# Text feed-forward in three single passes, offsets of the normalisations on ScalarE, and a reordered embedding

### Which function is being tuned?

```python
x = emb[tokens] + pos_enc(S, D)[None, :, :]
...
h = layer_norm(x + attn_out, g1, beta1)
ff = jax.nn.relu(h @ w1.T + b1) @ w2.T + b2     # w1: 1024 x 256
return layer_norm(h + ff, g2, beta2)
...
# layer 0: the normalised sum is added to h; layer 1: the normalised h is normalised again
h = h + _L0_attn_ref(_layernorm(h, axis=-1), ...)    # ends in (hres - mu) / sqrt(var + eps) * ln_g + ln_b
h = h + _L1_attn_ref(_layernorm(h, axis=-1), ...)    # begins with _layernorm(x, gamma, beta)
```

### What was edited?

- The feed-forward splits x, w1, w2 and the hidden blocks into a high and a low part in a rounded float32 type (`F32R`) and multiplies high by high, high by low and low by high, all into one PSUM group. The loop is unrolled over 32 hidden blocks; TensorE runs two blocks of the first product ahead of the second.
- In the normalisations, gamma, beta and the second output's offset move from GpSimd to ScalarE, the diagonals get four buffers instead of two, and the addition to h follows each chunk in the loop.
- Of the scan's four weight subtractions GpSimd keeps one; three are VectorE's.
- The embedding loads text tables first, turns and copies each sequence as it arrives, and does the image patches last.

```diff
+    DIAGS = 4
...
-                if n >= 2:
-                    pool.wait_ge(self.spread, n - 1)
-                to = self.diag[0:r, n % 2, 0, :].rearrange("p (t q) -> p t q", q=r)
+                if n >= self.DIAGS:
+                    pool.wait_ge(self.spread, n - self.DIAGS + 1)
...
-            n = i - 6
-            if n >= 0:
-                self.affine(nc, pool, n, landed)
-
-    def affine(self, nc, pool, n, landed):
+
+    def affine(self, nc, act, n, landed):
         if self.gamma is not None:
             for sem, value in landed if n == 0 else ():
-                pool.wait_ge(sem, value)
-            pool.wait_ge(self.scaled, n + 1)
+                act.wait_ge(sem, value)
+            act.wait_ge(self.scaled, n + 1)
             for k in range(KD):
-                last = nc.gpsimd.tensor_scalar(self.final(k, n), self.at(self.out, k, n), self.gamma[:, k:k + 1],
-                                               self.beta[:, k:k + 1], ALU.mult, ALU.add)
+                last = nc.scalar.activation(self.final(k, n), self.at(self.out, k, n), ACT.Identity,
+                                            scale=self.gamma[:, k:k + 1], bias=self.beta[:, k:k + 1])
             last.then_inc(self.normed, 1)
         if self.second is not None and self.second[3] is not None:
-            pool.wait_ge(self.scaled_2, n + 1)
+            act.wait_ge(self.scaled_2, n + 1)
             for k in range(KD):
                 to = self.at(self.second[0], k, n)
-                nc.gpsimd.tensor_scalar(to, to, self.second[3][:, k:k + 1], None, ALU.add)
-
-    def scalar(self, nc, act):
+                nc.scalar.activation(to, to, ACT.Identity, bias=self.second[3][:, k:k + 1])
+
+    def scalar(self, nc, act, landed=()):
         ac = nc.scalar
         r = self.tile
         ac.activation(self.warm[:], self.eps[:, 0:1], ACT.Sqrt)
-        for i in range(self.n + (3 if self.second is None else 4)):
+        for i in range(self.n + 5):
...
+            if i >= 5:
+                self.affine(nc, act, i - 5, landed)
...
-        if self.add_to is not None:
-            for n in range(self.n):
-                dve.wait_ge(self.normed, n + 1)
-                ve.tensor_tensor(self.all(self.add_to, n), self.all(self.add_to, n), self.all(self.out, n), ALU.add)
+            n = i - 7
+            if self.add_to is not None and n >= 0:
+                self.add(nc, dve, n)
+
+    def add(self, nc, dve, n):
+        dve.wait_ge(self.normed, n + 1)
+        nc.vector.tensor_tensor(self.all(self.add_to, n), self.all(self.add_to, n), self.all(self.out, n), ALU.add)
...
-        for n in which[::2]:
+        for n in which[:1]:
...
-        for n in which[1::2]:
+        for n in which[1:]:
...
+            sp.dma_start(pos[:], dram["c_pos_txt"]).then_inc(pos_landed, 16)
+            w_text.load(sp)
+            for a, b in ((patches, "patches"), (w, "L0_tok_W"), (vec, "tok_vec"), (pos_img, "L0_tok_pos_embedding")):
                 sp.dma_start(a[:], dram[b]).then_inc(landed, 16)
-            w_text.load(sp)
+            sp.wait_ge(w_text.landed, 16 * w_text.LOADS)
...
+            place_rows(0)
+            for b in range(NB):
+                if b + 1 < NB:
+                    place_rows(b + 1)
+                copy_turned(b)
+            place_images()
 
         @block.tensor
         def _(pe):
-            pe.wait_ge(landed, 16 * 5)
+            def turn_rows(b):
+                pe.wait_ge(placed, b + 1)
+                for t in range(b * TT, (b + 1) * TT):
+                    if t >= 5:
+                        pe.wait_ge(copied, t - 4)
+                    for k in range(KD):
+                        mm = nc.tensor.transpose(ps[:, t % 5, k * P:(k + 1) * P], rows[:, t, k * P:(k + 1) * P],
+                                                 g.ident[:])
+                    mm.then_inc(turned, 1)
+
+            for b in range(NB):
+                if b == NB - 1:
+                    w_text.tensor(pe, ps[:, 5])
+                turn_rows(b)
+            pe.wait_ge(landed, 16 * 4)
             for m in range(KD):
                 for k in range(KP):
                     mm = nc.tensor.matmul(ps_i[:, m, 0:N_P], w[:, k, m * P:(m + 1) * P], patches[:, k, :],
                                           start=(k == 0), stop=(k == KP - 1))
...
+        xs = [sc.sb(f"x{n}", [P, KD, 2, S_TXT], F32R) for n in range(2)]
+        w1s = [sc.sb(f"w1{n}", [P, KD, NF * P], F32R) for n in range(2)]
+        w2s = [sc.sb(f"w2{n}", [P, NF, D], F32R) for n in range(2)]
+        hid = sc.sb("hid", [P, TH, S_TXT])
+        hs = [sc.sb(f"h{n}", [P, TH, S_TXT], F32R) for n in range(2)]
+        ps_h = sc.ps("ps_h", [P, 4, 512])
+        ps_y = sc.ps("ps_y", [P, 2, KD, 512])
...
+        PASSES = ((0, 0), (0, 1), (1, 0))
 
         @block.tensor
         def _(pe):
-            def up(b, f):
-                pe.wait_ge(hid_done, b * NF + (f + 1))
+            mm_ = nc.tensor.matmul
+
+            def up(u):
+                b, f = units[u]
+                if f == 0:
+                    pe.wait_ge(x_low, b + 1)
+                if b == 0 and f % HALF == 0:
+                    pe.wait_ge(w1_low, f // HALF + 1)
+                if u >= 4:
+                    pe.wait_ge(h_taken, u - 3)
                 for k in range(KD):
-                    mm = nc.tensor.matmul(ps_h[f % 2][:], w1[:, k, f * P:(f + 1) * P], at(x, k, b),
-                                          start=(k == 0), stop=(k == KD - 1))
-                mm.then_inc(h_ready, 1)
-
-            with nc.tensor.Fori(0, NB) as b:
-                up(b, 0)
-                for f in range(NF):
-                    if f + 1 < NF:
-                        up(b, f + 1)
-                    if f == 0:
-                        pe.wait_ge(y_used, b + 1)
-                    pe.wait_ge(hid_done, b * NF + (f + 3))
-                    for m in range(KD):
-                        mm = nc.tensor.matmul(ps_y[:, m, :], w2[:, f, m * P:(m + 1) * P], hid[:, f % 2, :],
-                                              start=(f == 0), stop=(f == NF - 1))
-                mm.then_inc(y_ready, 1)
+                    for n, (a, c) in enumerate(PASSES):
+                        mm = mm_(ps_h[:, u % 4, :], w1s[a][:, k, f * P:(f + 1) * P], xs[c][:, k, b % 2, :],
+                                 start=(k == 0 and n == 0), stop=(k == KD - 1 and n == 2))
+                mm.then_inc(h_filled, 1)
+
+            def down(u):
+                b, f = units[u]
+                pe.wait_ge(h_low, u + 1)
+                if b == 0 and f % HALF == 0:
+                    pe.wait_ge(w2_low, f // HALF + 1)
+                if f == 0 and b >= 2:
+                    pe.wait_ge(y_taken, b - 1)
+                for m in range(KD):
+                    for n, (a, c) in enumerate(PASSES):
+                        mm = mm_(ps_y[:, b % 2, m, :], w2s[a][:, f, m * P:(m + 1) * P], hs[c][:, u % TH, :],
+                                 start=(f == 0 and n == 0), stop=(f == NF - 1 and n == 2))
+                mm.then_inc(h_used, 1)
+
+            up(0)
+            up(1)
+            for u in range(len(units)):
+                if u + 2 < len(units):
+                    up(u + 2)
+                down(u)
 
         @block.scalar
         def _(act):
-            nc.scalar.copy(hid[:, 0, 0:1], g.ident[:, 0:1]).then_inc(hid_done, 2)
-            with nc.scalar.Fori(0, NB) as b:
-                for f in range(NF):
-                    act.wait_ge(h_ready, b * NF + (f + 1))
-                    nc.scalar.activation(hid[:, f % 2, :], ps_h[f % 2][:], ACT.Relu,
-                                         bias=b1[:, f:f + 1]).then_inc(hid_done, 1)
+            ac = nc.scalar
+
+            def split_x(b):
+                if b >= 2:
+                    act.wait_ge(h_filled, (b - 1) * NF)
+                ac.copy(xs[0][:, :, b % 2, :], of_batch(x, b)).then_inc(x_high, 1)
+
+            split_x(0)
+            for n in range(2):
+                ac.copy(w1_half(w1s[0], n), w1_half(w1, n)).then_inc(w1_high, 1)
+            for n in range(2):
+                ac.copy(w2_half(w2s[0], n), w2_half(w2, n)).then_inc(w2_high, 1)
+            for u, (b, f) in enumerate(units):
+                act.wait_ge(h_filled, u + 1)
+                if u >= TH:
+                    act.wait_ge(h_low, u - TH + 1)
+                ac.activation(hid[:, u % TH, :], ps_h[:, u % 4, :], ACT.Relu, bias=b1[:, f:f + 1]).then_inc(h_taken, 1)
+                act.wait_ge(h_taken, u + 1)
+                if u >= TH:
+                    act.wait_ge(h_used, u - TH + 1)
+                ac.copy(hs[0][:, u % TH, :], hid[:, u % TH, :]).then_inc(h_high, 1)
+                if f == 1 and b + 1 < NB:
+                    split_x(b + 1)
+
+        @block.gpsimd
+        def _(pool):
+            for n in range(2):
+                pool.wait_ge(w2_high, n + 1)
+                nc.gpsimd.tensor_tensor(w2_half(w2s[1], n), w2_half(w2, n), w2_half(w2s[0], n).bitcast(F32),
```

(129 more changed lines are left out.)

### What did one profiled run look like?

The page is one execution under the profiler, slowest core; times in us unless marked ns, Lnnn a source line. Parts: engine busy times, 40 slices in busy tenths (PEclk is TensorE's granted clock), DMA queues, the critical chain, the costliest instruction groups (busy, mean ns, idle before and its releaser), DMA issues. The chain is left out here.

```text
span 2798.5 us, 33454 instructions
## 1 busy us (share of the span) xinstructions
PE 2334.9 (83%) x12418; PEld 1578.3 (56%) x12418; DVE 1268.4 (45%) x2278; ACT 824.7 (29%) x1614; POOL 665.2 (24%) x809
## 2 busy tenths in 40 slices
PE   4999889777776778599978966899988897699995
PEld 3444334445554556499866744555544675466664
DVE  4777620365553466476343233444423553422222
ACT  1555512132231322443133422322314222122221
POOL 4011020333332334532102742000011100122222
PEclk7999989878888688699978977999978997699998
DMA  3000000020000312100030240000000004411113
GB/s 80 1 1 1 1 30 0 15 14 1 1 1 1 89 36 58 50 1 1 1 119 18 95 112 16 1 1 1 1 11 25 1 1 144 163 33 33 35 29 108
DMA packets 48983, 93.01 MB, mean 33 GB/s; under 512 B 17938, under 2 KB 33310, under 8 KB 47040
## 3 DMA queue, kind: packets, MB, share of 16 engines
q1 hardware_dynamic: 30120, 55.52, 6.2%
q0 software_dynamic: 15456, 26.42, 3.9%
q10 hardware_dynamic: 3256, 9.00, 1.1%
HBM read 68.13 MB, written 22.78 MB: 32 GB/s over the span
## 5 line engine op out<-in xcount | busy, mean ns | idle before, releaser
L652 PE MATMUL m_ps<-m_w,m_xt 128*128 (+1 forms) x744 | 293.9, 536 | 0.4 <-issue 0.4
L1009 DVE TENSOR_TENSOR m_hid<-m_act_g,m_ps 128x229 f32<-128x229 f32 (+1 forms) x168 | 64.6, 384 | 365.8 <-ACT m_act_g L822 365.8
L652 PEld LDWEIGHTS m_ps<-m_w,m_xt 128*128 128x128 f32 (+1 forms) x744 | 134.8, 192 | 102.0 <-issue 86.6
L686 PE MATMUL m_ps<-m_w,m_ht 114*128 (+2 forms) x744 | 179.0, 381 | 2.1 <-ACT m_y L843 1.5
L3087 DVE TENSOR_REDUCE ta_mx<-ta_ps_s 128x2 f32<-128x1024 f32 x128 | 150.7, 1219 | 48.1 <-PE ta_ps_s L2930 48.0
L1807 PE MATMUL sb_ps<-sb_uh,s_abc 128*128 128x276 f32 x768 | 152.9, 296 | 5.9 <-POOL sb_ul L1913 5.9
L759 POOL DMA_INDIRECT s_y<-m_y,m_slot x84 | 83.0, 989 | 292.0 <-ACT m_y L843 292.0
L3045 ACT ACTIVATE ta_pt<-ta_ps_s 128x1024 f32<-128x1024 f32 x128 | 124.6, 1023 | 67.4 <-PE ta_ps_s L2946 66.7
L686 PEld LDWEIGHTS m_ps<-m_w,m_ht 114*128 114x128 f32 (+2 forms) x744 | 133.0, 190 | 18.4 <-issue 3.4
L1807 PEld LDWEIGHTS sb_ps<-sb_uh,s_abc 128*128 128x128 f32 x768 | 124.7, 192 | 7.2 <-POOL sb_ul L1913 3.9
L822 ACT ACTIVATE m_act_g<-m_ps 128x229 f32<-128x229 f32 (+2 forms) x186 | 65.5, 352 | 194.3 <-PE m_ps L652 194.3
(11 more groups left out here) (756 smaller groups left out, 5155.6 us busy)
## 6 DMA issues: line engine op xcount, KB each, us to landing
m_w<-in_m_w SPq DMA_DIRECT2D x8, 2144.0 KB, 8.9
m_w<-in_m_w SPq DMA_DIRECT2D x1, 5120.0 KB, 20.8
f_w<-in_f_w SPq DMA_DIRECT2D x27, 128.0 KB
tx_w<-in_L_txt_w SPq DMA_DIRECT2D x2, 1024.0 KB
s_rows<-f_rows SPq DMA_DIRECT2D x2, 1008.0 KB
s_extra<-f_zero SPq DMA_DIRECT2D x1, 2016.0 KB
s_rows<-m_rows ACTq DMA_DIRECT2D x6, 336.0 KB
s_rows<-g_xn ACTq DMA_DIRECT2D x6, 336.0 KB
```

Of the source, the lines that this page charges most:

```text
L652: mm = nc.tensor.matmul(ps[0:n, u_bank(q, c), 0:2 * (f1 - f0)], xt[q % 2][:, k, 0:n], both[:, :, k, f0:f1], start=(k == 0), stop=(k == KD ...
L686: mm = nc.tensor.matmul(ps[0:n, Y_BANK, 0:D], ht[q % 2][0:FT[f], f, 0:n], of[0:FT[f], f * D:(f + 1) * D], start=(f == 0), stop=(f == NF - 1))
L1009: v.tensor_tensor(hid[q % 2][:, f0:f1], act_g[q % len(act_g)][:, f0:f1], ps[:, u_bank(q, c), f1 - f0:2 * (f1 - f0)], ALU.mult).then_inc(hi ...
```

### What were the times without the change?

| | us |
|---|---|
| median of 3 runs (lowest, highest) | 2802.45 (2800.17, 2806.13) |
| the profiled execution: its time | 2800.31 |
| its span | 2798.5 |
| TensorE matmuls busy | 2334.9 (83%) |
| VectorE busy | 1268.4 (45%) |
| ScalarE busy | 824.7 (29%) |
| GpSimd busy | 665.2 (24%) |
| mean granted TensorE clock | 0.88 |

### What did the forecast say?

The prediction took TensorE to bound the text feed-forward and GpSimd the ends of several normalisations. Savings of 18 + 8 + 6 + 3 + 1 + 1 = 37 us gave 2765 us, range 2752 to 2779.

### Did it help?

New time over old: 0.9864, so faster.

| | before | after |
|---|---|---|
| median of 5 runs (lowest, highest) | 2802.45 us (2796.54, 2812.04) | 2765.85 us (2757.46, 2767.01) |
| span of the profiled execution | 2798.5 us | 2764.0 us |
| ratio to before, 95% interval | | 0.9864 (0.9842 to 0.9887) |

What follows compares the result with a forecast made beforehand.

Steps and rivals of the forecast that it cites:

- The feed-forward, forecast as 18 us less: Text feed-forward: 384 single passes take 88 us instead of 110, 22 us less, minus about 4 us of splitting: net 18.
- less 4 us of splitting up front: Start of the feed-forward: its stream waits about 4 us until x and half of w1 are split on ScalarE and VectorE.
- The strongest way to be slower: Feed-forward: the unrolled stream starves at 4.2 us per hidden block, not 2.8, adding 45 us, 2810 us; slower had chance 0.03.
- The normalisation with the second output, forecast as 8 us at its tail: Normalisation with the second output: offsets on ScalarE and one GpSimd subtraction left end it near 1163 instead of 1171.6: 8 us.
- 1 us for all four-buffer diagonals: Normalisations: four diagonal buffers save 1 us.
- The three subtractions on VectorE: End of the second output's normalisation: three of the weight subtractions go to VectorE at 2.3 us each.
- The normalisation with the addition, forecast as 6 us: Normalisation with the added output: GpSimd's offsets hold the last addition; on ScalarE, about 0.5 us each, they save 6 us.
- the end follows the last scaling: Normalisation with the added output: with offsets on ScalarE its end comes behind the last scaling, 6 us less.
- The two text normalisations, forecast as 3 us together: Both text normalisations end on the same GpSimd offsets; moving these gives 3 us together.
- The embedding, forecast as 1 us less: Embedding: interleaved copies save 5 us, but the patches' matmuls (5.6 us) now run last on TensorE, leaving 1 us.
- 5 us of earlier copies outweigh the image matmuls at the end: Embedding: interleaving copies saves 5 us against patch matmuls of 5.6 us run last, with 1 us left as gain.

### Why was the prediction right, and where its terms were off?

The forecast was 2765 us (2752 to 2779); measured were 2765.85. Not every term held.

- **The feed-forward, forecast as 18 us less: right, and the main cause.** The step was: 128 full float32 products at 0.86 us become 384 single passes at 0.23, less 4 us of splitting up front. Measured in the steady stretch: 3.43 us per hidden block before, 2.71 after, so 32 x 0.72 = 23 us; TensorE's first product starts 2.7 us later, counted from the start of the normalisation ahead (26.8 against 24.1). The stretch of both went from 139.1 to 118.5 us, 20.6 less, of which the normalisation gave 0.6 (23.8 to 23.2 us up to the feed-forward's first instruction). In size the step was 2 us short. With the new feed-forward alone in the old kernel the stretch took 118.5 us too and the kernel 2778.76; with the new stream but full float32 products it took 137.9 and the kernel 2784.5. So the main cause of the faster kernel is that three single passes, 0.68 us, replace a full float32 product of 0.86 us; the unrolling and the deeper buffers gave at most 1.2 us. The Trainium skill's page "FP8 and Floating Point Precision", section TensorE Precision Notes, counts four passes through the array for true FP32. The traces agree nearly: 0.86 / 0.226 = 3.8, as a single pass here takes 0.226 us where a quarter of a full product is 0.215.
- **The strongest way to be slower, a starving stream at 4.2 us per block: didn't come.** After its start TensorE waited for nothing in the stage; ScalarE's 1.31 us and VectorE's 0.7 us per block fitted into 2.71.
- **The normalisation with the second output, forecast as 8 us at its tail and 1 us for all four-buffer diagonals: the sum nearly right, the split wrong.** It fell from 57.3 to 45.1 us, 12.2. Of these 2.3 lie ahead of the first scaling, where the code does the same and the profile after had the higher granted clock (0.76 against 0.61 in the first 6 us); that is luck. From the first scaling on the stage fell from 41.8 to 31.9 us, 9.9. The tail, from the last scaling to the next stage, went from 17.1 to 12.4 us: 4.7, not 8. Two steps failed. The three subtractions on VectorE were to take 2.3 us each beside GpSimd's, but the first took 4.91, as it waited for GpSimd's to end. And they were to follow the last scaling, but started 2.85 us later, as ScalarE casts the weights behind the offsets that it was given; with the offsets back on GpSimd that wait was gone. The diagonals were mis-sized the other way. With only two of them in the new kernel the part from the first scaling on took 36.7 us, 4.9 more: a chunk then goes round a ring of 3.81 us in which TensorE idles 1.0 us at half clock, while with four TensorE runs without gaps and the clock rises to 0.96 before the last chunks. With the offsets back on GpSimd that part took 3.3 us more, with the old sharing of the subtractions 2.1 more; the three sum to 10.3, near the 9.9 of all at once.
- **The normalisation with the addition, forecast as 6 us: 2.4 in the profiles, 3.7 by the code.** Ahead of its first scaling the profile after took 1.3 us longer at a lower granted clock (0.59 against 0.95); from there on the stage fell from 22.9 to 19.2 us. The step "the end follows the last scaling" failed: the addition of a chunk stands seven steps behind its centring and three behind its scaling in VectorE's loop, so four of six still come after the last scaling, 3.4 us. With the offsets back on GpSimd the part from the first scaling on took 22.8 us, so moving them is the whole gain. An offset on ScalarE takes 0.68 us, not the forecast 0.5, and is no faster than GpSimd's 0.65. What is gone is the waiting: before, three of GpSimd's last eight took 1.44, 2.06 and 2.05 us while VectorE added to h.
- **The two text normalisations, forecast as 3 us together: 1.6.** The first gave 0.6 us, up to the feed-forward's first instruction, the second 1.0. How much of this is the offsets' and how much the clock's was not tried.
- **The embedding, forecast as 1 us less: 1.5 us more.** The step that failed is that 5 us of earlier copies outweigh the image matmuls at the end. From the addition to the last text rows to the stage's end the old order took 5.6 to 5.7 us in three profiles, the new one 6.7 to 7.6 in five: what it saves on copies it pays, and more, in image work behind the last gather.

The forecast sum was 37 us; the rewritten stages gave 34.7 in the profiles. The misses (3.2 us more for the second output's normalisation, 2.3 of them the clock's; 0.6 more for the text stages; 3.6 less for the addition, 1.3 of them the clock's; 2.5 less for the embedding) partly cancelled. Stages that the change hardly touches moved by -3.8 to +4.5 us and cancelled too, so the closeness of 2765 to 2765.85 is partly luck; the sign and the size of the largest term are not.

### What carries over to other kernels?

Where TensorE is busy without a gap on full float32 products, splitting into high and low parts with three single passes cut the time per block to 0.79, if the splits fit into other engines' idle time: they cost about 3 us once, at the start. Before sharing elementwise work between VectorE and GpSimd, add up their times: here the two took turns wherever VectorE read two operands from SBUF, the on-chip memory. And an addition set behind a long lag in an engine's own loop is not interleaved; count how many stand after the last chunk. To compare a stage between two single profiles, cut it where the code begins to differ and look at the granted clock ahead of the cut: here that made 2.3 us in one stage and 1.3 the other way in another.

### What did the runs show of the hardware?

- VectorE and GpSimd excluded one another on `tensor_tensor` with both inputs in SBUF: 2.28 us alone, 4.91 when begun 1.75 us into GpSimd's 4.51 us. That is GpSimd's end at 1130.74 plus 2.28 = 1133.0; measured 1132.9. The run with two on each engine agrees (13.2 us elapsed, 13.5 summed). The Trainium skill, page "SBUF — State Buffer", section Who interferes with whom, says that a VectorE instruction with two SBUF inputs contends with a GpSimd instruction that reads SBUF, and that this contention is "an exclusive lock". The traces agree with it, also where VectorE came first: in the kernel before, an offset of GpSimd that started at 1155.6 us, while VectorE subtracted (1154.69 to 1159.33), took 4.72 us, where the median of its kind is 1.21.
- The granted clock fell within the text attention at places that differ between executions of the same code. The window 160.8 to 172.8 us of the kernel before:

```profile
160.80:172.80 12.00, 11.73 (x81) 6.12 (x82) 9.60 (x9) 5.77 (x7) 5.40 (x5) 1.00 0.01 1
```

and of the kernel after, which has begun the stage 1.5 us later:

```profile
160.80:172.80 12.00, 12.00 (x74) 6.58 (x70) 7.34 (x7) 4.69 (x7) 2.54 (x2) 0.75 0.00 1
```

TensorE was busy 11.73 and 12.00 of 12 us, yet the clock was 1.00 and 0.75, which means the lower level for half of the window. At 304.8 to 316.8 us it was 1.00 and 0.63. If TensorE set the pace throughout, the two dips cost at most 12 x 0.25 = 3.0 and 12 x 0.37 = 4.4 us; the attention grew by 3.1, and over eight profiles took 322.0 to 326.5 us. Its mean clock was 0.95 in the shortest of them, 0.94 in the kernel before (323.4 us) and 0.93 in the other six (323.7 to 326.5). That the dips make that spread is read from the windows and was not tried; nor was what sets them off.
